# One accumulating DMA for two running sums, and two more split tiles, in a three-layer interaction network

**Trace summary.** The page is one execution under the profiler, slowest core; times in us unless marked ns, Lnnn a source line. Parts: engine busy times, 40 slices in busy tenths (PEclk is TensorE's granted clock), DMA queues, the critical chain, the costliest instruction groups (busy, mean ns, idle before and its releaser), DMA issues. The chain is left out here.

```text
span 585.3 us, 7717 instructions
## 1 busy us (share of the span) xinstructions
PE 550.2 (94%) x2024; PEld 379.6 (65%) x2024; DVE 551.1 (94%) x512; ACT 406.4 (69%) x538; POOL 525.6 (90%) x323
## 2 busy tenths in 40 slices
PE   0496999999999999999999999999999999999986
PEld 0364677676767767676667767676766766666654
DVE  3799999999999999999999999999999999999972
ACT  2665677696867768586776869677786967677662
POOL 0375999999999999999999999999999999999984
PEclk9988999999999999999999999999999999999999
DMA  8993858291846739193763919376491838540001
GB/s 342 419 408 162 342 207 297 82 356 67 329 173 230 272 105 354 49 349 145 256 246 136 357 41 338 132 281 220 164 335 66 320 118 279 206 145 1 1 0 36
DMA packets 20126, 122.40 MB, mean 209 GB/s; under 512 B 2320, under 2 KB 2960, under 8 KB 7568
## 3 DMA queue, kind: packets, MB, share of 16 engines
q1 hardware_dynamic: 19824, 121.32, 55.5%
q10 hardware_dynamic: 288, 0.92, 0.5%
HBM read 121.70 MB, written 0.52 MB: 209 GB/s over the span
## 5 line engine op out<-in xcount | busy, mean ns | idle before, releaser
L522 POOL TENSOR_TENSOR zl<-z,zh 128x512 fp32r<-128x512 f32 (+1 forms) x288 | 487.2, 1728 | 51.2 <-ACT zh L436 50.8
L618 PE MATMUL acc<-zh,wh 128*128 128x512 f32 x576 | 300.8, 526 | 30.0 <-DVE zl L360 24.8
L436 ACT ACTIVATE zh<-z 128x512 fp32r<-128x512 f32 (+1 forms) x288 | 228.1, 797 | 117.2 <-DVE z L347 102.7
L347 DVE TENSOR_TENSOR z<-xb,h_in 128x1024 f32<-128x1024 f32 x256 | 302.9, 1214 | 3.1 <-issue 2.6
L618 PE MATMUL acc<-zl,wh 128*128 128x512 f32 x560 | 221.7, 396 | 0.0
L618 PE MATMUL acc<-zh,wl 128*128 128x512 f32 x528 | 209.3, 396 | 0.0
L618 PE MATMUL acc<-z,wn 128*128 128x512 f32 x352 | 181.5, 597 | 0.0
L618 PEld LDWEIGHTS acc<-zh,wh 128*128 128x128 f32 x576 | 109.0, 189 | 103.8 <-issue 65.2
L618 PEld LDWEIGHTS acc<-zh,wl 128*128 128x128 f32 x528 | 100.3, 190 | 56.6 <-issue 42.8
L618 PEld LDWEIGHTS acc<-zl,wh 128*128 128x128 f32 x560 | 105.9, 189 | 24.6
L436 ACT ACTIVATE zh<-zv 128x1024 fp32r<-128x1024 f32 x96 | 91.7, 956 | 37.1 <-DVE zv L347 34.5
(11 more groups left out here) (21 smaller groups left out, 36.8 us busy)
## 6 DMA issues: line engine op xcount, KB each, us to landing
xb<-in_x_rows SPq DMA_DIRECT2D x80, 1024.0 KB, 6.4
xr<-in_xr_rows SPq DMA_DIRECT2D x16, 1024.0 KB, 5.7
xr<-in_xr_rows SPq DMA_DIRECT2D x16, 768.0 KB, 4.6
x<-in_x_rows SPq DMA_DIRECT2D x16, 256.0 KB, 3.4
xb<-in_w SPq DMA_DIRECT2D x2, 1280.0 KB, 15.6
out<-z SPq DMA_DIRECT2D x1, 512.0 KB, 3.0
xb<-in_w0a ACTq DMA_DIRECT2D x1, 448.0 KB, 4.8
xb<-in_w0b ACTq DMA_DIRECT2D x1, 448.0 KB, 8.2
```

What stands on the lines that cost most here:

```text
L347: dve.tensor_tensor(to, xs[0:rw, t0:t0 + n, :], h[layer][0:rw, :].unsqueeze(1).to_broadcast([rw, n, B]), ALU.mult).then_inc(z_made, 1)
L436: act.activation(zh[0:rw, zh_at(slot):zh_at(slot) + k, :], src, ACT.Copy).then_inc(zh_ready, 1)
L522: pool.tensor_tensor(zl[0:rw, slot, 0:p, :], z[0:rw, slot, 0:p, :], hi.bitcast(F32), ALU.subtract).then_inc(pool_split, 1)
L618: mm = pe.matmul(acc[layer][:], w, zz, start=first and k == order[0] and m == 0, stop=last and k == order[-1] and m == len(terms) - 1)
```

**Timings so far.**

| what | value |
|---|---|
| time, median of 3 runs | 587.81 us (587.32 to 587.94) |
| profiled execution: its own time | 587.23 us |
| profiled execution: span | 585.3 us |
| busy PE / DVE / ACT / POOL | 550.2 / 551.1 / 406.4 / 525.6 us |
| L522 POOL splits, x288 | 487.2 us, mean 1728 ns |
| L543 and L529 POOL additions, x16 and x15 | 20.9 and 19.5 us, mean 1305 and 1302 ns |
| L618 PE native `acc<-z,wn`, x352 records | mean 597 ns |
| L618 PE split `zh,wl` and `zl,wh`, x528 and x560 | mean 396 and 396 ns |
| PEld L618 waiting for POOL zl L522 | 21.5 us in total, 57 times |

**Computes.**

```python
x: (512, 39, 16); W0: (39*39, 128); W1, W2: (39*64, 128)
h = x
for i, (W, b) in enumerate(zip(Ws, bs)):
    z = einsum('bfd,bgd->bfgd', x, h)
    cur = relu(einsum('bfgd,fgl->bld', z, W.reshape(39, Fk, 128)) + b[None, :, None])
    if i != 2:
        h, direct = cur[:, :64], cur[:, 64:]
    else:
        direct = cur
    outs.append(direct)
return concatenate(outs, axis=1).sum(-1)      # (512, 256)
```

**Patch.**

`direct01` and `direct2` become halves of one tile, as do `sum01` and `sum2`. From iteration 1 on GpSimd issues, after its split of step 1, one DMA that adds the `direct` tile to the `sums` tile, in place of its two additions per iteration. The last additions stay on GpSimd and VectorE. One step of layer 1 (group 5) and one of layer 2 (group 3) go from one split and one native tile to two split tiles; `zh` gets two tiles for every ring slot. GpSimd's loop is unrolled by two further iterations ahead of it.

```diff
-       1: [VV, PN, PP, PN, VV, PN, PP, PN, PN, PS],
-       2: [PP, PN, VV, PN, PP, PN, VV, PN, PN, PS]}
+       1: [VV, PN, PP, PN, VV, PP, PP, PN, PN, PS],
+       2: [PP, PN, VV, PP, PP, PN, VV, PN, PN, PS]}
...
-    return slot // 2 * 3 + slot % 2 * 2
+    return slot * 2
...
-        zh = sb("zh", [P, RING // 2 * 3, B], F32R)
+        zh = sb("zh", [P, RING * 2, B], F32R)
...
+        direct = sb("direct", [P, 2, B], F32)
+        sums = sb("sums", [P, 2, B], F32)
+        direct01, direct2, sum01, sum2 = direct[:, 0, :], direct[:, 1, :], sums[:, 0, :], sums[:, 1, :]
...
-                if layer == 1:
-                    act.wait_ge(added01, i + 1)
+                if layer == 1 and not (isinstance(i, int) and i < 1):
+                    act.wait_ge(summed, 16 * i)
...
-                act.wait_ge(added2, i)
+                if isinstance(i, int) and i == D:
+                    act.wait_ge(total2, 1)
+                else:
+                    act.wait_ge(summed, 16 * i)
...
                 for s in steps_of(i):
+                    due = s == 1 and not (number and i < 1)
+                    if due:
+                        pool.wait_ge(acc_read[0], i + 1)
+                        pool.wait_ge(acc_read[1], i)
+                        if not (number and i == 1):
+                            pool.wait_ge(acc_read[2], i - 1)
+                            pool.wait_ge(summed, 16 * (i - 1))
                     split_products(i, s)
-                    if s == 1 and not (number and i < 1):
-                        add_first(i - 1)
-                    if s == B_LAST + LAG[2] + 1 and not (number and i < 1):
-                        add_last(i)
+                    if due:
+                        pool.dma_start(sums[:], direct[:], accum_op=ALU.add).then_inc(summed, 16)
+                    if number and i == D - 1 and s == STEP[2, 5]:
+                        pool.wait_ge(acc_read[2], D - 1)
+                        pool.wait_ge(summed, 16 * (D - 1))
+                        pool.tensor_tensor(sum2[:], sum2[:], direct2[:], ALU.add).then_inc(total2, 1)
...
                 if s == STEP[2, TAIL]:
-                    add_first(D - 1)
-                    pool.wait_ge(added01, D + 1)
+                    pool.wait_ge(acc_read[1], D)
+                    pool.wait_ge(pool_split, pool_over(D, STEP[2, TAIL]))
+                    pool.wait_ge(total2, 1)
+                    pool.tensor_tensor(sum01[H:L, :], sum01[H:L, :], direct01[H:L, :], ALU.add).then_inc(total01, 1)
+                    pool.wait_ge(total01, 1)
...
-    nc = bacc.Bacc("TRN2", target_bir_lowering=False, num_devices=1)
+    nc = bacc.Bacc("TRN2", target_bir_lowering=False, num_devices=1, dynamic_dma_scratch_size=4096)
```

More of the change, by code:

```diff
@@ L115 @@
         assert _v + _p + _n == tiles_of(_layer, _t // GROUP)
-        assert _v + _p <= 2 - STEP[_layer, _t // GROUP] % 2
         _to = SPLIT if _t % GROUP < _v + _p else NATIVE
@@ L220, in cin_kernel @@
         acc_read = {n: sem(f"acc{n}_read") for n in (0, 1, 2)}
-        added01, added2 = sem("added01"), sem("added2")
+        cleared, summed = sem("cleared"), sem("summed")
+        total01, total2 = sem("total01"), sem("total2")
         turned, out_ready, out_done = sem("turned"), sem("out_ready"), sem("out_done")
@@ L379, in iteration @@
                     split(i, waiting)
-            dve.memset(sum01[:], 0.0).then_inc(added01, 1)
-            dve.memset(sum2[:], 0.0).then_inc(added2, 1)
+            dve.memset(sums[:], 0.0).then_inc(cleared, 1)
+            dve.memset(direct2[:], 0.0).then_inc(cleared, 1)
             dve.wait_ge(w0_in, 32)
@@ L406, in _ @@
             dve.wait_ge(acc_read[2], D)
-            dve.wait_ge(added2, D)
-            dve.tensor_tensor(sum2[:], sum2[:], direct2[:], ALU.add).then_inc(added2, 1)
+            dve.wait_ge(total2, 1)
+            dve.tensor_tensor(sum2[:], sum2[:], direct2[:], ALU.add).then_inc(total2, 1)
             dve.wait_ge(turned, 1)
@@ L493, in _ @@
             act.wait_ge(bias_in, 16)
-            act.wait_ge(added01, 1)
+            act.wait_ge(cleared, 2)
             relu_out(0, -1, None, groups_over(-1, C_LAST), sum01[0:H, :])
@@ L523, in split_products @@
                                    ALU.subtract).then_inc(pool_split, 1)
[L525 to L543, removed]
             def iteration(i):
@@ L547, in iteration @@
                 for s in steps_of(i):
-                    split_products(i, s)
-                    if s == 1 and not (number and i < 1):
-                        add_first(i - 1)
-                    if s == B_LAST + LAG[2] + 1 and not (number and i < 1):
-                        add_last(i)
+                    due = s == 1 and not (number and i < 1)
[5 more added lines that the diff above has]
+                            pool.wait_ge(summed, 16 * (i - 1))
+                    split_products(i, s)
+                    if due:
[4 more added lines that the diff above has]
+                        pool.tensor_tensor(sum2[:], sum2[:], direct2[:], ALU.add).then_inc(total2, 1)
             for s in steps_of(-1):
                 split_products(-1, s)
+            pool.wait_ge(cleared, 2)
             pool.wait_ge(acc_read[0], 1)
             iteration(0)
-            with pool.Fori(0, (D - 4) // 2) as pair:
+            iteration(1)
+            iteration(2)
+            with pool.Fori(1, (D - 4) // 2) as pair:
                 iteration(2 * pair + 1)
@@ L636, in _ @@
             pe.wait_ge(ident_in, 16)
-            for layer, total, added, count in ((1, sum01, added01, D + 1), (2, sum2, added2, D + 1)):
+            for layer, total, added, count in ((1, sum01, total01, 1), (2, sum2, total2, 2)):
                 pe.wait_ge(added, count)
```

**Outcome.** The edit cost 1.1% of the run time.

The change makes the kernel slower: 593.73 us median of 5 runs (593.39 to 594.36) against 587.81 us (586.71 to 588.06), a ratio of 1.0108, 95% interval [1.0096, 1.0119]. The profiled execution took 593.73 us, its span 591.9 us.

The account below looks back on a forecast made before the run. The prediction took VectorE to bound the loop at 33.80 us per iteration, with GpSimd's DMA issue just fitting. The loop added nothing and the end 0.5 to 1.2 us: 587.81 plus about 1 us, predicted 588.9 us, range 586.9 to 597.

Parts of the forecast that it names:

- its likeliest case: Steady loop: GpSimd's DMA issue, taken as 1.15 us, just fits the about 1.2 us left per iteration, so the loop adds nothing.
- VectorE as the bound of the loop: Steady loop: VectorE, busy 69.12 of 70.00 us, sets the pace at 33.80 us per iteration.
- VectorE's only wait: VectorE in the loop: it waits only 0.41 us per iteration, for ScalarE's rounding at a step that is not touched.
- The sum itself: GpSimd per iteration: 0.87 us idle, 2.61 us less additions, 2.28 us more splits, about 1.2 us left for the DMA's issue.
- the 1.15 us taken for it: GpSimd's issue of the accumulating DMA: the middle of the bounds 0.41 and 1.89 us, which just fits.
- The DMA's upper case: GpSimd in the loop: at 1.89 us of issue it becomes the pace, 0.7 us times 14 iterations, about 10 us.
- TensorE's shorter work: TensorE: split tiles take less time, which frees nothing in the loop; in the not-slower case it takes 0.5 us off the tail.
- The end: GpSimd's last three splits end about 1.1 us later; with a slightly later last layer 1, 0.5 to 1.2 us are added.
- the hiding: At the end, TensorE's backlog hides half of the about 1.1 us by which GpSimd's last splits end later.

**Why the prediction held, and where its steps failed.**

The prediction said 588.9 us, 0.2% slower, with 586.9 to 597 as its range; 593.73 us is slower, as forecast, and lies in it. But the loop, for which it counted nothing in its likeliest case, brought most of the loss, so that the mechanism was in part another than the one forecast.

VectorE as the bound of the loop held for the kernel before, and not for the changed one. Its own work is 33.4 us per iteration in every kernel that was run, but in the changed kernel a circle of waits through GpSimd, TensorE and ScalarE sets the pace at 34.13 us, and VectorE waits for it.

The step that failed was that VectorE's only wait is for a rounding that the change does not touch, and that GpSimd therefore matters only by its sum: 0.87 us idle, 2.61 us of additions away, 2.28 us of splits more, about 1.2 us left for the DMA's issue. The sum itself was right: the issue takes 0.86 us on GpSimd and holds the next split up for 0.61 us, less than the 1.15 us taken for it, and GpSimd keeps 0.83 us idle per iteration (0.33 us of it because the iteration is longer). But idle time is no store to draw from. GpSimd's time counts by the split at which it is late. The main cause of the measured outcome is the second split tile in layer 1's group 5: it makes GpSimd reach the split of layer 1's next to last step later (1.1 us more work, of which the DMA in place of an addition gives back about 0.65), TensorE then works without a pause from there to the end of layer 0, ScalarE's ReLU of layer 0 waits for that, and the rounding that VectorE needs next stands behind this ReLU in ScalarE's order. VectorE waits 0.30 us more per iteration, and the iteration goes from 33.80 to 34.13 us, which with 0.4 us in the first iteration makes 4.8 us over the loop. With the DMA and this tile alone the kernel took 593.67 us, as slow as with everything; with the DMA and the other tile (layer 2, group 3) alone 589.45 us, although both kernels do the same work. With both tiles kept and only the in-loop DMA left out (so that the sums lack the loop's terms), which frees 0.61 us of GpSimd ahead of that step, the iteration was back at 33.82 us and the time at 589.21 us.

The DMA's upper case, 1.89 us of issue and GpSimd as the pace, did not come. The range reached 597 us by it, and held the time for another reason: that was luck.

TensorE's shorter work freed nothing that shows in the loop, as said. It was 2.0 us of busy time in sum, and between the late split and the end of layer 0, where TensorE's pace counts after the change, neither of the two tiles lies.

The end was said to cost 0.5 to 1.2 us, with half of it hidden by TensorE's backlog. From the last layer 1 on it cost 2.0 us, 0.8 up to the last ReLU and 1.2 behind it. The direction was right, the hiding was not: TensorE had no backlog there, and waited 1.36 us for a split of GpSimd, for 0.23 before. The longer split there is innocent: without it, with the DMA alone, the stretch behind the last ReLU takes 29.4 us as well (587.6 less 558.2), for 28.2 before. It is the addition, which now stands right ahead of GpSimd's last splits of layer 2. The 0.8 us up to the last ReLU go with the two further split tiles: with the DMA alone that stretch took 29.1 us, with one of the tiles 29.5 or 29.6, with both 30.0, for 29.2 before; by which wait, the runs leave open. With the DMA alone the kernel took 589.07 us, and with that addition put back to where GpSimd waits anyway 587.36 us, the time of before.

**What to carry to other kernels.**

Idle time in an engine's sum is room only for work that stands between the result others wait for and that idle time: here a further split behind that point cost nothing in the loop, and one ahead of it 0.3 us per iteration, with 1.9 us of the engine idle. Follow the wait of the pacing engine back through each engine's fixed order, and ask for every added microsecond whether it stands before or after that point. An operation moved to another engine can make a third one's instruction longer as well, and an engine that works in a fixed order passes that on to whatever stands behind it: by the traces, 0.43 us more of rounding on ScalarE, which is busy 70 to 71%, cost 5 to 7 us in two other places tried for a split tile (594.70 and 596.73 us, for 589.45 without it). Work that an engine does in the loop for free can still cost nearly its full length at the end (1.2 us for an addition of 1.3), so place the last additions by the waits of the end, not by those of the loop.

**What the runs showed of the hardware.**

An accumulating DMA of 512 KB from one tile in SBUF to another holds GpSimd 0.60 to 0.67 us in a steady iteration by the start of its next split, although its record is 0.86 us long, and lands 4.5 us after issue (median). The Trainium skill, in "Perfetto Trace Analysis", section "DMA Instruction — SWDGE (GPSIMD)", says that such a record ends when the descriptors are written, and not when the data have landed; the trace agrees that it ends long before the landing, with 0.86 against 4.5 us, and does not show the writing of descriptors. The loads beside it show no clear loss: the 1024 KB loads of `xb` took 6.3 us to landing, for 6.4 before, and the 768 KB loads of `xr` 5.1 for 4.6, but 4.4 to 5.2 in the other kernels with this DMA.

An addition of 64 partitions on GpSimd takes as long as one of 128: 1.29 and 1.31 us for 512 elements each. Halving the partitions in the last addition saves none of its time on GpSimd.
